# Linear cross-attention: the keys' feature map in plain float32 on four row groups, attend on quarters of the array, work reordered

**Trace summary.** The page is one execution under the profiler, slowest core; times in us unless marked ns, Lnnn a source line. Parts: engine busy times, 40 slices in busy tenths (PEclk is TensorE's granted clock), DMA queues, the critical chain, the costliest instruction groups (busy, mean ns, idle before and its releaser), DMA issues. The chain is left out here.

```text
span 1421.0 us, 26743 instructions
## 1 busy us (share of the span) xinstructions
PE 1369.0 (96%) x10801; PEld 1100.5 (77%) x10839; DVE 916.3 (64%) x1718; ACT 536.8 (38%) x932; POOL 185.7 (13%) x230
## 2 busy tenths in 40 slices
PE   6999999999999999999999999999669999999997
PEld 5898989889898998999898889989535555555553
DVE  5347456745755664574566457556469888888984
ACT  3333333332233333223323323232135564656554
POOL 1000000000000000000000000000034454444441
PEclk9999999999999999999999999999879999999998
DMA  5242233312122222221222222112351111111110
GB/s 164 79 148 72 72 96 103 112 49 74 50 57 73 60 82 62 61 57 50 73 81 61 66 57 57 50 50 50 94 192 45 53 59 44 66 44 66 44 37 23
DMA packets 89842, 100.72 MB, mean 71 GB/s; under 512 B 30672, under 2 KB 55792, under 8 KB 89616
## 3 DMA queue, kind: packets, MB, share of 16 engines
q1 hardware_dynamic: 89456, 98.77, 23.0%
q10 hardware_dynamic: 288, 0.52, 0.2%
HBM read 79.87 MB, written 19.40 MB: 70 GB/s over the span
## 5 line engine op out<-in xcount | busy, mean ns | idle before, releaser
L1322 PE MATMUL fbank<-wgvT,hT 128*128 128x512 bf16 x775 | 182.8, 383 | 3.9 <-ACT hT L1128 1.8
L683 DVE TENSOR_TENSOR vones<-bank,bv_bc 128x512 f32<-128x512 f32 (+1 forms) x96 | 66.4, 691 | 178.3 <-PE bank L745 178.3
L743 PE MATMUL bank<-ctxT_hi,wkT_hi 128*128 128x362 f32 x512 | 174.0, 340 | 2.8 <-DVE woT_lo L574 1.5
L701 DVE TENSOR_SCALAR kmap<-bank,mask_cur 128x512 f32<-128x512 f32 (+1 forms) x192 | 130.8, 744 | 66.1 <-PE bank L745 65.3
L744 PE MATMUL bank<-ctxT_lo,wkT_hi 128*128 128x362 f32 x512 | 169.2, 331 | 0.0
L745 PE MATMUL bank<-ctxT_hi,wkT_lo 128*128 128x362 f32 x512 | 168.7, 329 | 0.0
L743 PE MATMUL bank<-wvT_hi,ctxT_hi 128*128 128x512 f32 (+1 forms) x384 | 160.2, 417 | 3.8 <-DVE kT_lo L668 2.3
L744 PE MATMUL bank<-wvT_lo,ctxT_hi 128*128 128x512 f32 (+1 forms) x384 | 151.6, 395 | 0.0
L745 PE MATMUL bank<-wvT_hi,ctxT_lo 128*128 128x512 f32 (+1 forms) x384 | 151.3, 394 | 0.0
L1322 PEld LDWEIGHTS fbank<-wgvT,hT 128*128 128x128 bf16 x800 | 73.9, 99 | 98.7 <-DVE u L1193 10.9
L515 ACT ACTIVATE kT_hi<-bank,bias_col 128x361 fp32r<-128x361 f32 x128 | 71.8, 562 | 181.9 <-PE bank L745 181.9
(11 more groups left out here) (149 smaller groups left out, 2564.0 us busy)
## 6 DMA issues: line engine op xcount, KB each, us to landing
ctx_nat<-in_ctx SPq DMA_DIRECT2D x32, 512.0 KB, 5.4
w_stage<-in_L_ffn_w_gv SPq DMA_DIRECT2D x32, 512.0 KB, 4.7
w_stage<-in_L_ffn_w_out SPq DMA_DIRECT2D x16, 512.0 KB, 5.2
ctx_nat<-in_ctx SPq DMA_DIRECT2D x32, 210.0 KB, 5.8
x_nat<-in_x SPq DMA_DIRECT2D x8, 800.0 KB
attn_scratch<-attn_sb SPq DMA_DIRECT2D x32, 200.0 KB, 3.1
w_stage<-attn_scratch SPq DMA_DIRECT2D x25, 256.0 KB, 2.9
w_stage<-in_x SPq DMA_DIRECT2D x25, 256.0 KB, 3.0
```

What stands on the lines that cost most here:

```text
L683: nc.vector.tensor_tensor(vones[0:n, j, HD:HD + NH * HD], m_bank(("v", r, j))[0:n, :], bv_bc[0:n, :], ALU.add).then_inc(v_ok, 1)
L701: nc.vector.tensor_scalar(kmap[0:n, j, half * 512:(half + 1) * 512], m_bank(("kmap", r, i))[0:n, :], 0.0, mask_cur[0:n, r % 2, j:j + 1], A ...
L743: nc.tensor.matmul(out_, lh, rh, start=(k == 0), stop=False)
L1322: last = nc.tensor.matmul(bank[GV[j % 2][w]][:], hT[:, c, :], wgvT[:, c, w * HID + j * 512:w * HID + (j + 1) * 512], start=(c == 0), stop= ...
```

**Starting point.**

| what | value |
|---|---|
| median of 3 runs | 1424.72 us (1424.57 to 1424.75) |
| the profiled execution: time, span | 1422.84 us, 1421.0 us |
| busy over the span: TensorE products, weight loads | 1369.0 us (96%), 1100.5 us (77%) |
| busy over the span: VectorE, ScalarE, GpSimd | 916.3 us (64%), 536.8 us (38%), 185.7 us (13%) |
| mean granted clock of TensorE | 0.985 of full speed |
| VectorE, 400 to 600 us: busy | 112.25 us |
| ScalarE, 400 to 600 us: busy | 62.47 us |
| eviction of mapped keys (VectorE, 128x512), mean of 192 | 744 ns |
| reciprocal of denominators (VectorE, 128x200), mean of 64 | 1403 ns |
| copy of denominators (ScalarE, 64x200), mean of 128 | 331 ns |

**Task.**

```python
q = heads(query, Wq, bq, Sq); k = heads(key, Wk, bk, Sk); v = heads(value, Wv, bv, Sk)
q_prime = relu(einsum('bhnd,fd->bhnf', q, Wqf))
k_prime = relu(einsum('bhnd,fd->bhnf', k, Wkf)) * attention_mask[:, None, :, None]
kv    = einsum('bhnf,bhne->bhfe', k_prime, v)
qkv   = einsum('bhmf,bhfe->bhme', q_prime, kv)
k_sum = sum(k_prime, axis=2)
out   = qkv / (einsum('bhmf,bhf->bhm', q_prime, k_sum) + 1e-08)
...
x = x + tanh(g_xattn) * (out @ Wo.T + bo)     # query = layernorm(x), key = value = ctx
x = x + tanh(g_ffn) * ffn(layernorm(x))       # a second stage of the kernel
```

**Modification.** The keys are kept once, as float32 (`kT`), and their feature map is one float32 product a head and token tile: 32 rows of keys (128 tokens as weights) times a 32x64 map, where the four heads of a chunk lie on four groups of 32 rows of the array and write to four different banks. That makes 48 products a batch in place of 36 split ones of 256 columns. VectorE empties two banks in one instruction, so the mapped keys lie in another order (head within chunk first). The attend product goes by head: 64 features by 64 columns (32 of values, 32 of ones) by 100 queries, each head on a quarter of the array; `kv_sb` is a plain copy of the kv bank by ScalarE in place of the block-diagonal one, which two engines made. On TensorE the order for a batch becomes: keys; three times a third of kv, the transposes of the next context's tile, and the mapped keys of a token tile; attend; values. The denominators are taken over in four copies of 32x400, inverted in one reciprocal of 128x400, and multiplied in four products of 32x400; evictions follow the new order.

```diff
-            bdk = (sb("bdk_hi", [P, F4], F32R), sb("bdk_lo", [P, F4], F32R))
+            fmap_k = sb("fmap_k", [P, FD])
...
-            kT = (sb("kT_hi", [P, KC, SK], F32R), sb("kT_lo", [P, KC, SK], F32R))
+            kT = sb("kT", [P, KC, SK])
...
-            kvbd = sb("kvbd", [P, NP, P])
-            recip = sb("recip", [P, 2, 2, SQ])
-
-            mask_nat = recip[0:B].rearrange("p a b t -> p (a b t)")[:, 0:SK]
+            kv_sb = sb("kv_sb", [P, NP, 2 * HD])
+            recip = sb("recip", [P, KC * SQ])
...
+            bank = [mem.enter_context(nc.psum_tensor(f"bank{i}", [P, 512], F32)) for i in range(2)]
+            m_banks = mem.enter_context(nc.psum_tensor("m_banks", [P, 4, 512], F32))
+            bank += [m_banks[:, i, :] for i in range(4)]
+            bank += [mem.enter_context(nc.psum_tensor(f"bank{i}", [P, 512], F32)) for i in range(6, 8)]
...
-                M_RING += [("kt", r, c) for c in range(KC)] + [("v", r, j) for j in range(NT)]
+                M_RING += [("kt", r, c) for c in range(KC)] + [("kmap", r, i) for i in range(HPC * NT)]
+                M_RING += [None] + [("v", r, j) for j in range(NT)]
                 M_RING += [("qt", 0, c) for c in range(KC)] if r == 0 else []
-                M_RING += [("kmap", r, i) for i in range(2 * NT)]
                 M_RING += [("qmap", 0, p) for p in range(NP)] if r == 0 else []
...
+            def value_rows(w, s):
+
+                return slice(s * FD + w * HD, s * FD + (w + 1) * HD)
+
+            def den_rows(w, s):
+
+                return slice(s * FD + (1 - w) * HD, s * FD + (2 - w) * HD)
+
+            def head_rows(w, s):
+
+                k = 2 + (1 - s) if w else s
+                return slice(k * HD, (k + 1) * HD)
...
-                    def kv_blocks(b):
+                    def kv_copy(b):
                         act.wait_ge(kv_mm, b + 1)
-                        dst, src = block_diagonal(0)
-                        nc.scalar.activation(dst, src, ACT.Copy).then_inc(kvbd_top, 1)
+                        nc.scalar.activation(kv_sb[:].rearrange("f p e -> f (p e)"), bank[KV_BANK][:], ACT.Copy).then_inc(kv_ok, 1)
 
                     def denominators(b):
 
                         for w in range(2):
-                            act.wait_ge(attn_mm, 2 * b + w + 1)
-                            if not (isinstance(b, int) and b == 0):
+                            act.wait_ge(attn_mm, b + 1)
+                            if b:
                                 act.wait_ge(attn_ok, 4 * b - 2 + 2 * w)
-                            src = bank[ATTN_BANKS[w]][:, 0:4 * SQ].rearrange("p (j q t) -> p q j t", q=2, t=SQ)
-                            for q in range(2):
-                                to, frm = slice(q * FD, (q + 1) * FD), slice((1 - q) * FD, (2 - q) * FD)
-                                last = nc.scalar.activation(recip[to, w, :, :], src[frm, q, :, :], ACT.Copy, bias=DEN_EPS)
-                            last.then_inc(den_ok, 1)
+                            for s in range(2):
+                                last = nc.scalar.activation(recip[value_rows(w, s), :], bank[ATTN_BANKS[w]][den_rows(w, s), 0:KC * SQ],
+                                                            ACT.Copy, bias=DEN_EPS)
+                        last.then_inc(den_ok, 1)
...
-                                nc.scalar.activation(kT[0][:, c, :], m_bank(("kt", r, c))[:, 0:SK], ACT.Identity,
-                                                     bias=bias_col[:, 1, c:c + 1]).then_inc(kt_hi, 1)
+                                nc.scalar.activation(kT[:, c, :], m_bank(("kt", r, c))[:, 0:SK], ACT.Identity,
+                                                     bias=bias_col[:, 1, c:c + 1]).then_inc(kt_ok, 1)
                                 if r == 0 and not first:
                                     hi_x(g, mode, c)
                             if first and r == 0:
@@ -521,25 +524,24 @@
                                 for m in range(KC):
                                     hi_x(g, mode, m)
                                     setup_weight("v", m, START_DONE + m)
+                            for j in range(NT):
+                                if j == NT - 1 and not (first and r == 0):
+                                    kv_copy(b - 1)
+                                if not (mode == "last" and r == GB - 1):
+                                    hi_ctx(g, mode, r + 1, j)
+                            if first and r == 0:
                                 for m in range(KC):
                                     setup_weight("q", m, WV_DONE + m)
-                            if not (first and r == 0):
+                            else:
+                                denominators(b - 1)
...
                     def attn_out(g, r):
 
                         b, par = g * GB + r - 1, (r - 1) % 2
-                        if not (isinstance(g, int) and (g == 0 and r < 3)):
+                        if b >= 2:
                             dve.wait_ge(attn_st[par], (g * (GB // 2) + (r - 1 - par) // 2) * 16)
+                        dve.wait_ge(den_ok, b + 1)
+                        nc.vector.reciprocal(recip[:], recip[:]).then_inc(recip_ok, 1)
+                        dve.wait_ge(recip_ok, b + 1)
                         for w in range(2):
-                            dve.wait_ge(den_ok, 2 * b + w + 1)
-                            nc.vector.reciprocal(recip[:, w, :, :], recip[:, w, :, :]).then_inc(recip_ok, 1)
-                            dve.wait_ge(recip_ok, 2 * b + w + 1)
-                            src = bank[ATTN_BANKS[w]][:, 0:4 * SQ].rearrange("p (j q t) -> p q j t", q=2, t=SQ)
-                            for q in range(2):
-                                rows = slice(q * FD, (q + 1) * FD)
-                                nc.vector.tensor_tensor(attn_sb[rows, par, 2 * w:2 * w + 2, :], src[rows, q, :, :],
-                                                        recip[rows, w, :, :], ALU.mult).then_inc(attn_ok, 1)
+                            for s in range(2):
+                                nc.vector.tensor_tensor(attn_sb[head_rows(w, s), par, :, :].rearrange("p c t -> p (c t)"),
+                                                        bank[ATTN_BANKS[w]][value_rows(w, s), 0:KC * SQ], recip[value_rows(w, s), :],
+                                                        ALU.mult).then_inc(attn_ok, 1)
...
-                            for c in range(KC):
-                                dve.wait_ge(kt_hi, b * KC + c + 1)
-                                nc.vector.scalar_tensor_tensor(kT[1][:, c, :], m_bank(("kt", r, c))[:, 0:SK], bias_col[:, 1, c:c + 1],
-                                                               kT[0][:, c, :].bitcast(F32), ALU.add, ALU.subtract
-                                                               ).then_inc(kt_lo, 1)
-                                if r == 0 and not first:
+                            if r == 0 and not first:
+                                for c in range(KC):
                                     lo_x(g, mode, c)
                             if first and r == 0:
                                 setup_small()
@@ -676,8 +663,20 @@
                                     lo_x(g, mode, m)
                                     setup_weight("v", m, START_DONE + m)
                                 dve.wait_ge(bv_ld, 16 * BV_LOADS)
+                            dve.wait_ge(mask_ok, b + 1)
+                            for j, (t0, n) in enumerate(TT):
+                                dve.wait_ge(kmap_mm, b * NT + j + 1)
+                                for half in range(2):
+                                    nc.vector.tensor_scalar(
+                                        kmap[0:n, j, half * 512:(half + 1) * 512].rearrange("p (k f) -> p k f", k=2),
+                                        m_banks[0:n, 2 * half:2 * half + 2, 0:KC * FD], 0.0, mask_cur[0:n, r % 2, j:j + 1],
+                                        ALU.max, ALU.mult).then_inc(kmap_ok, 1)
+                                if not (mode == "last" and r == GB - 1):
+                                    lo_ctx(g, mode, r + 1, j)
                             if mode != "sum":
                                 ternary(g, mode, r)
+                            if not (first and r == 0):
+                                attn_out(g, r)
                             for j, (t0, n) in enumerate(TT):
                                 dve.wait_ge(v_mm, b * NT + j + 1)
                                 nc.vector.tensor_tensor(vones[0:n, j, HD:HD + NH * HD], m_bank(("v", r, j))[0:n, :], bv_bc[0:n, :], ALU.add
@@ -686,23 +685,6 @@
                                     for m in range(2 * j, 2 * j + 2):
                                         if m < KC:
                                             setup_weight("q", m, WV_DONE + m)
-                                elif not (mode == "last" and r == GB - 1):
-                                    lo_ctx(g, mode, r + 1, j)
```

(147 more changed lines are left out.)

40 lines of the change are left out of this document (10 added, 30 removed).

**Predicted.** The prediction took TensorE to bound the kernel in attention: 1.55 us saved less 0.8 lost is 0.75 us a batch, 24 us in all, with about 2 us given back at the end, making 1403 us, range 1370 to 1440.

**After the run.** The edit saved 1.8% of the run time.

The changed kernel takes 1398.71 us (1397.85 to 1398.87, four runs) against 1424.74 us before: a ratio of 0.9823, 95% interval 0.981 to 0.9836, or 26 us less. The forecast was 1403 us.

The account below looks back on a forecast made before the run.

Parts of the forecast that it names:

- all four terms of a batch: TensorE, per batch: mapped keys save 0.95 us, attend saves 0.6; changes of shape cost 0.5, emptying banks 0.3.
- The keys' low half is off the path.: VectorE and ScalarE have slack in mid attention, so dropping the low half that VectorE made saves no time.
- Keys' map: Mapped keys on TensorE: 96 instructions at 35 ns take 3.4 us a batch instead of 4.34, 0.95 us saved.
- strongest counter-case: Mapped keys' weight loads overlap only within rounds of four: 4.6 us, each batch loses 0.8 us, 1450 us; slower had chance 0.22.
- Attend: Attend product on TensorE: 32 instructions at 35 ns take 1.1 us a batch instead of 1.70, 0.6 us saved.
- Changes of shape: kv, transposes and mapped keys alternate three times on TensorE: six more changes at about 0.08 us cost 0.5 us a batch.
- Waits for banks: Four banks emptied between token tiles by two evictions of 0.74 us, mostly hidden: an estimated 0.3 us lost a batch.
- The longer chain of denominators behind the last batch: After the last batch's attend, the longer denominator chain gives back about 2 us, once.

**Why the prediction was right.**

The time came out at 1398.71 us, 4 us below the forecast of 1403. The forecast summed TensorE's time a batch: two products become shorter, changes of array shape and waits for banks cost part of that. These terms are the ones that the runs show, and their signs were right. That the sum came so close is luck: all four terms of a batch were too small, by a fifth to almost a half of what was measured, so that gains and costs erred alike, and what the batches saved beyond the forecast went into a loss that comes once and that no term had.

**Main cause.** TensorE bounds the attention stage, and per batch its attend product went from 1.70 to 0.93 us, 25.5 us less in all after a slightly longer end. The keys' feature map saved another 41.5 us, but the order of work that it needs cost 42.4 us (34.5 behind the transposes, 7.9 in kv). With everything of the change but the attend part the kernel took 1422.04 us, a ratio of 0.9991 (0.998 to 1.0002). The net gain is the attend product's; the rest breaks even over the whole kernel.

**The attend part can't have it alone.** Put into the old kernel by itself, it made the kernel 35 us slower (1458.57 us, ratio 1.0248). Its single reciprocal of 400 columns (2.65 us) waits for all copies of denominators, and in the old order VectorE then still had to make the low half of the keys, which the values' bank waits for: TensorE lost up to 3.07 us at a time there. With the reciprocal cut to 32 columns that kernel took 1415.15 us, so the loss is VectorE's chain and not the shape of the attend product (that cut, which leaves out most of the inverse, goes further than the chain had grown, so its 43 us are an upper bound for what the growth cost). In the changed kernel the low half doesn't exist, and the attend outputs are made while TensorE spends 8.5 us on values. So the keys' map pays in another coin: it earns nothing itself, and makes room for the attend part. That it takes the keys' map to make this room is not shown: no run kept the low half and moved it ahead of the attend outputs in VectorE's queue.

**"The keys' low half is off the path."** The forecast concluded this from the slack of VectorE and ScalarE in the old kernel. It nearly held there, where TensorE waited only 2.3 us in all for the low half; but in one batch of four there was no slack left (those waits, of up to 0.3 us), and with the attend part alone the low half became the limit, 21.4 us. The forecast took the two parts as separate terms of a sum; they aren't.

**Keys' map, forecast 0.95 us a batch, measured 1.34.** Small float32 products on four row groups cost 33 ns a step with their weight load, where 35 was assumed from the kv product's 31; the third tile, with 105 tokens as weights, takes 0.90 instead of 1.05 us. The strongest counter-case, weight loads that overlap only within a round of four, would have needed 4.6 us a batch for 96 steps; they took 3.0. (Its 1450 us doesn't follow from its own terms: 0.26 us lost on the map and 0.8 on shapes and banks, less attend's 0.6, are 0.46 us a batch, about 1440 us.)

**Attend, forecast 0.6 us a batch, measured 0.77:** 29 ns a step against 35.

**Changes of shape, forecast 0.5 us a batch, measured 0.9.** This term was mis-sized most. The forecast counted six more changes and priced each by the delay of the second product behind it (0.08 us). It read that price between attend and the next keys in the kernel before, where both products use the whole array of 128 by 128, so it isn't the price of a change of shape. The cost shows elsewhere: between products of one shape the next stage starts 0.16 to 0.24 us before the modelled end of the last (transposes of 0.60 us gave way to values after 0.36), while at most changes it starts 0.07 us before it (kv 1.15 us, next after 1.08; transposes 0.66, next after 0.58; mapped keys 1.12, next after 1.05). That is an estimated 0.1 to 0.2 us lost at each change, and there are nine more a batch. The three that stand behind the transposes (0.65 us without the waits for banks) and the two more behind kv (0.25 us) make the 0.9; the others are inside the mapped keys and attend as measured. This fits what the Trainium skill says in "TensorEngine Tiling (Array Packing)", Key Properties: changing the tiling mode drains the engine. That the lost time is such a drain is read from starts and ends; no run here took the changes away by themselves.

**Waits for banks, forecast 0.3 us a batch, measured 0.4.** With half of the mapped keys' evictions on ScalarE the transposes' stage lost 13.6 us of the 34.5, and the kernel went to 1381.89 us (ratio 0.97). The wait is set by 0.2 us to the eviction, two evictions of 0.7 us and 0.26 us back, against a third of kv and four transposes. The Trainium skill says in "TensorEngine Tiling (Array Packing)", PSUM Bottleneck, that tiling speeds up TensorE but not the copies out of PSUM, which may become the bottleneck after a fourfold speedup, and that both ScalarE and VectorE should make them. This run agrees, and already with a keys' map that is 1.4 times as fast (139.2 to 97.7 us).

**The longer chain of denominators behind the last batch, forecast 2 us lost, measured 1.8.**

**A loss that no term had.** The weights of the output projection are set up once, between the eighth and the ninth batch. In the old order the mapped keys and attend hid their load; in the new one TensorE waits 5.15 us for it, and its granted clock is 0.50 for the next 10 us or so (1.00 in the same stretch before). These two batches took 6.4 us longer where two others save 2.0: some 8 us lost.

Together the forecast had 1.55 us saved and 0.8 lost a batch, 0.75 net. From the thirteenth batch on measured are 2.3 (the values, with no transposes between them, give 0.15 more) and 1.3, 1.0 net. Over 32 batches that would be 32 us; less 8 at the output weights and 2 at the end leaves 22, and the spans differ by 24.1 (the first seven batches save 1.2 us each). The forecast had 22.

**What to carry to other kernels.**

Price a stage from its start to the next stage's start, with the changes of array shape around it, rather than from its own products: here a feature map that became 41 us shorter was worth nothing, since the order of work that hides its bank evictions cost 42 us in changes of shape and waits. Parts of a change aren't terms of a sum when they share an engine in order: ask of each what stands behind it in that engine's queue, and how much slack that has in the tightest batch, not on average. When work is moved, ask also what it had hidden where it stood, work that comes only once included. When several row groups fill all banks at once, the eviction is the next limit, so share it between engines before anything else.

**What the runs showed of the hardware that was not expected.**

- Weight loads on row groups overlap deeply: 3072 loads of 32x128 float32 with a mean of 181 ns are busy for 92.0 us together, not 556.

```profile
L865 PE MATMUL m_banks<-fmap_k,kT 32*128 32x64 f32 (+1 forms) x3072 | 103.3, 270 | 12.2 <-DVE kmap L670 3.9 <-issue 0.5
L865 PEld LDWEIGHTS m_banks<-fmap_k,kT 32*128 32x128 f32 (+1 forms) x3072 | 92.0, 181 | 29.4 <-DVE kmap L670 24.2 <-issue 5.2
```

- Short waits of TensorE can cost about as much again by the clock as by themselves. With two waits of 1.8 us between token tiles the granted clock fell to 0.50 (1.2 of 2.4 GHz) and stayed there through the work behind them, so that an unchanged attend product took 3.43 instead of 1.70 us (medians of the batches without a queries' map behind it). Over that kernel these waits are 114.7 us, and an estimated 125 us more went into slower work (mapped keys 51, attend 54, keys 15, queries' map 6). After a single wait of 3.07 us the clock was 0.52 over the next 3 us. In the changed kernel, with waits of a few tenths, it is 1.00 between 400 and 600 us, and 0.50 behind the one wait of 5.15 us.
- VectorE's reciprocal is dear by its columns: on 128 rows 2.65 us for 400, 1.40 us for 200, 0.35 us for 32, where a multiplication of 32x400 takes 0.57 us.
